# Moving the turn of a group's attention outputs to the end of its TensorE slot

## The chip, the cores and the metric

The kernel runs on one core of one Trainium2 chip. The metric is the device time of one execution, in microseconds. Three timed runs of the kernel before gave 2330.95, 2331.63 and 2331.65 us; the median is 2331.63 us.

## The reference, cut to what matters

The input is 16 batches of 512 tokens with 256 features in float32. Four residual layers follow each other, each behind a layer norm: a spectral layer, a mixture of experts, an attention with a position bias, and the same mixture of experts again. The change lies in the third, the attention:

```python
qkv = x @ W_in + b_in                                   # [16, 512, 768]
q, k, v = (split(t) for t in jnp.split(qkv, 3, axis=-1))   # 16 heads of 16
scores = jnp.einsum('bhqd,bhkd->bhqk', q, k) / sqrt(16)
attn = jax.nn.softmax(scores + bias, axis=-1)
out = jnp.einsum('bhqk,bhkd->bhqd', attn, v)
out = out.transpose(0, 2, 1, 3).reshape(b, s, e)
x = x + out @ W_out + b_out
```

## The kernel before

The attention stage works through 16 batches. A batch has four groups of four heads, and a group has eight **slots**, so a batch has 32 slots, t = 0 to 31. A slot is one piece of code, written out for each engine in `slot(b, kind, t)` inside the engine's own block; each engine runs its slots in program order, and semaphores tie the engines together. Nothing is planned at run time: the order of the statements in `slot` is the order of the instructions.

What TensorE (PE) does in a slot, in this order:

- `score` (L1688): two matmuls, the scores of two heads for one block of 128 queries, into two banks `b_s_ps`. It waits (`max_done`) until VectorE has finished with the first score bank of the slot before.
- `score_T` (L1701, L1708): the transposed scores of the group 13 slots behind, with the bias added by eight small matmuls out of a table (`b_table`), into `b_t_ps`. The width of these eight varies from slot to slot.
- `weigh` (L1727), in every odd slot: the probabilities by V, summed in one bank `b_o_ps` over the four odd slots of a group. The first of a group (slots 25, 1, 9, 17) also waits (`o_scaled`) until VectorE has read the last group out of that bank.
- the **turn of the group's outputs** (L1742), in slots 24, 0, 8 and 16: four transposes of `b_o_sb`, a copy of `b_o_ps` that ScalarE makes (L1535) as the last work of its slot before, back into `b_o_ps`, so that tokens are rows. It waits on `o_taken`, ScalarE's copy, and signals `o_turned`.
- use of the one bank `b_misc`: half a projection (`project_rows` L1674, six matmuls of 256 columns, or `project_qk` L1663, three matmuls of 512 columns), or a turn of other rows (L1653, L1760). The table `USES` says in which slots: slot 24 has the second half of `qk1`, slot 0 the first half of `qk2`, slot 8 the turn `oT0`, slot 16 the second half of `v1`, and slot 17 the turn `xT1`.

What VectorE (DVE) does in a slot, in this order: for each of the two score banks it adds the bias and takes the maximum (L1581, a custom instruction with a short read of its accumulator behind it, which signals `max_done`); in slots 24, 0, 8 and 16 it then waits for `o_turned` and normalises the group (`b_recip` L1590, `b_o_tok` L1598, which signals `o_scaled`), and forms the group's maxima (L1607, L1610, L1614), which SyncE carries through DRAM; then it takes projections out of `b_misc` (V in slots 12 and 16, L1622; the output in slots 28 and 31, L1630), and works on the norms of the next batch.

ScalarE (ACT) does the two exponentials of a slot (L1529), the copy of `b_o_ps` (L1535), and empties `b_misc` of q, k and turned rows (L1504, L1513, L1517, L1543). GpSimd splits numbers into two float16 parts, and SyncE issues the DMAs.

The first batch has no groups behind it in slots 0, 8 and 16. Behind the last batch come slots without scores (kind `end`), which finish the last groups. In the last batch slot 24 has no projection.

Of the kernel before, what the change touches and what calls it, by code (L numbers as in the profile page):

```python
# [15 lines left out]
P = 128  # L16
# [1220 lines left out]
def position_attention(nc, C):  # L1237
# [4 lines left out]
    QT = S // P  # L1242
# [3 lines left out]
    GROUP = SLOTS // (H // HG)  # L1246
    TABLE = C.TABLE
    xres, ident = C.xres, C.ident
# [9 lines left out]
    with ExitStack() as ctx:  # L1258
        def sb(name, shape, dt=F32):
            return ctx.enter_context(nc.sbuf_tensor(f"b_{name}", shape, dt))  # L1260

        def sem(name):
            return ctx.enter_context(nc.semaphore(f"b_{name}"))
# [3 lines left out]
        o_ps = ctx.enter_context(nc.psum_tensor("b_o_ps", [P, S], F32))  # L1267
# [19 lines left out]
        o_sb = sb("o_sb", [P, S])  # L1287
# [16 lines left out]
        o_taken = sem("o_taken")  # L1304
        o_turned = sem("o_turned")
# [13 lines left out]
        SCORE_T, WEIGH, TURN, NORM = 13, (17, 19, 21, 23), 24, 24  # L1319
# [14 lines left out]
        def turns_before(b, kind, use):  # L1334

            base = {"first": 2, "mid": 4 * b, "last": 4 * b, "end": 4 * b - 2}[kind]
            return base + [u for u in TURNS if u in names[kind]].index(use)
# [15 lines left out]
        def part_of(kind, t, use):  # L1353

            return USES[use].index(t) if use in names[kind] and t in USES[use] else None

        def taken_in(kind, t, use):

            return use in names[kind] and t == USES[use][-1]

        def batch_of(b, kind, i):

            return b if i >= 2 else b + 1

        def lags(kind, t, delay):

            return not (kind == "first" and t < delay) and not (kind == "end" and t >= delay)

        def of_group(kind, t, delay):

            return (t - delay) % GROUP == 0 and lags(kind, t, delay)
# [9 lines left out]
        with nc.Block() as block:  # L1381
# [263 lines left out]
            def _(pe):  # L1645
                def free_misc(b, kind, use):
                    need(pe, misc_free, uses_before(b, kind, use))
# [8 lines left out]
                def project_qk(b, kind, i, k):  # L1656
                    if k == 0:
                        free_misc(b, kind, f"qk{i}")
                    if i < 2:
                        pe.wait_ge(rows_split, 2 * turns_before(b, kind, f"xT{k}") + 2)  # L1660
                    at, par = (i % 2) * D + (i // 2) * P, batch_of(b, kind, i) % 2
                    for n, (w, xT) in enumerate(((w_in_hi, xT_hi), (w_in_lo, xT_hi), (w_in_hi, xT_lo))):
                        ins = pe.matmul(misc[:, :], w[:, k, at:at + P], xT[par][:, k, :], start=(k == 0 and n == 0),  # L1663
                                        stop=(k == KD - 1 and n == 2))
                    if k == KD - 1:
                        ins.then_inc(misc_done, 1)
# [12 lines left out]
                def score(b, t):  # L1679

                    T = b * SLOTS + t
                    g, hp, qt = t // GROUP, t % GROUP // QT, t % QT
                    if t % GROUP == 0:
                        pe.wait_ge(stack_in[g], READ * (b + 1))
                    need(pe, max_done, T * 2 - 1)
                    for e in range(2):
                        rows = slice(HALF * e, HALF * e + R_CLIP)
                        pe.matmul(bank(s_ps, e, t)[:, :], stacks[0][rows, g, hp, qt * P:(qt + 1) * P], stacks[1][rows, g, hp, :],  # L1688
                                  start=True, stop=True).then_inc(s_done, 1)

                def score_T(b, t):

                    v = (t - SCORE_T) % SLOTS
                    V = b * SLOTS + (t - SCORE_T)
                    g, kt, hp = v // GROUP, v % GROUP // 2, v % 2
                    if v % GROUP == 0:
                        pe.wait_ge(max_in[g], MAX_READ * (b + (1 if t >= SCORE_T else 0)))
                    need(pe, exp_done, V * 2 - 1)
                    for e in range(2):
                        rows = slice(HALF * e, HALF * e + R_END)  # L1700
                        pe.matmul(bank(t_ps, e, t)[:, :], stacks[1][rows, g, hp, kt * P:(kt + 1) * P], stacks[0][rows, g, hp, :],  # L1701
                                  start=True, stop=False)
                    for c in range(4):
                        for e in range(2):
                            h = HG * g + 2 * hp + e
                            rows, cols = slice(HALF * e, HALF * (e + 1)), slice(32 * c, 32 * (c + 1))
                            at, width = 8 * kt + 2 * c + S - A * (h + 1), A * (h + 1)
                            ins = pe.matmul(bank(t_ps, e, t)[cols, 0:width], eye2[rows, :], table[rows, at:at + width],  # L1708
                                            start=False, stop=True, tile_position=(HALF * e, 32 * c))
                            if c == 3:  # L1710
                                ins.then_inc(t_done, 1)

                def weigh(b, kind, t, kt):

                    g = group_of(t, WEIGH[kt])
                    n = b * 4 + (t - WEIGH[kt]) // GROUP
                    pe.wait_ge(exp_done, n * (2 * GROUP) + 4 * (kt + 1))
                    if n == 0 and kt == 0:
                        pe.wait_ge(v_const, 2)
                    if kt == 0:  # L1720
                        need(pe, o_scaled, n)
                    if g == 0 and kt % 2 == 0:

                        pe.wait_ge(misc_free, uses_before(b, kind, f"v{kt // 2}") + 1)
                    for h in range(HG):
                        at = (g * HG + h) * (HD + 1)
                        ins = pe.matmul(o_ps[32 * h:32 * (h + 1), :], v_sb[:, kt, at:at + 32], probsT[:, kt, h, :],  # L1727
                                        start=(kt == 0), stop=(kt == QT - 1), tile_position=(0, 32 * h))
                    ins.then_inc(pv_done, 1)

                def slot(b, kind, t):
                    if kind != "end":
                        score(b, t)
                    if lags(kind, t, SCORE_T):
                        score_T(b, t)
                    for kt in range(QT):
                        if of_group(kind, t, WEIGH[kt]):
                            weigh(b, kind, t, kt)
                    if of_group(kind, t, TURN):
                        pe.wait_ge(o_taken, b * 4 + (t - TURN) // GROUP + 1)  # L1740
                        for qt in range(QT):
                            ins = pe.transpose(o_ps[:, qt * P:(qt + 1) * P], o_sb[:, qt * P:(qt + 1) * P], ident[:, :])  # L1742
                        ins.then_inc(o_turned, 1)
                    for j in range(2):
                        i = part_of(kind, t, f"v{j}")
                        if i is not None:
                            project_rows(b, kind, f"v{j}", j, i, (xT_hi[b % 2], xT_lo[b % 2]),
                                         (w_in_hi[:, :, 2 * D:3 * D], w_in_lo[:, :, 2 * D:3 * D]))
                        i = part_of(kind, t, f"out{j}")
                        if i is not None:  # L1750
                            if i == 0:
                                pe.wait_ge(rows_split, 2 * turns_before(b, kind, "oT1") + 2)
                            project_rows(b, kind, f"out{j}", j, i, (oT_hi, oT_lo), (w_out_hi, w_out_lo))
                        if taken_in(kind, t, f"xT{j}"):
                            turn_x(b, kind, j)
                        if taken_in(kind, t, f"oT{j}"):
                            free_misc(b, kind, f"oT{j}")
                            pe.wait_ge(o_scaled, b * 4 - 2 + 2 * j)
                            for qt in range(QT):
                                ins = pe.transpose(misc[:, qt * P:(qt + 1) * P], o_tok[:, qt, j * P:(j + 1) * P], ident[:, :])  # L1760
                            ins.then_inc(misc_done, 1)
                    for i in range(4):
                        k = part_of(kind, t, f"qk{i}")
                        if k is not None:
                            project_qk(b, kind, i, k)

                pe.wait_ge(C.eye2_ready, 4)
                pe.wait_ge(C.rows_in, 16 * 8)
# [640 lines left out]
```

## Time and profile before

| | before |
|---|---|
| timed runs, median of 3 | 2331.63 us (2330.95 to 2331.65) |
| the profiled execution's own time | 2332.36 us |
| its span, first to last instruction | 2330.6 us |
| TensorE busy | 2107.9 us, 90% |
| VectorE busy | 1818.3 us, 78% |
| ScalarE busy | 1288.5 us, 55% |
| mean granted TensorE clock | 0.957 |

The profile is of one execution. Its own time is 1.8 us more than its span. Busy shares are means over stages with different limits: the attention stage lies between about 900 and 1913 us of the span, and from 1020 to 1860 us it repeats itself every 59.8 us, once per batch. A share of the span therefore says little here; the timeline of one such period says more. The chain that ended last, as the page gives it, follows the last stage, the second mixture of experts, and does not reach back into the attention.

### The profile page before, as it was taken

Reading aid. Unit: us, or ns where it says so; the run is one execution under the profiler, and the core shown is the slowest. Engines: PE = TensorE matmul, PEld = TensorE weight load, DVE = VectorE, ACT = ScalarE, POOL = GpSimd, SP = SyncE. Lnnn points to the kernel's source line nnn. Section 1 sums busy time; section 2 is a strip of 40 time slices with the busy share of each in tenths; the row PEclk is TensorE's granted clock in tenths of the full one; section 3 lists DMA queues with packets and bytes.
Section 4 is the critical chain, followed back from the end, with each engine's and each line's share of the span. In section 5 each row is a group of like instructions: output and inputs, shape, how many; then the busy total and the mean of one; then the engine's idle time right before and its main releaser. Section 6 shows DMA issues by size and latency. Waiting matters only on the chain. (4 is left out here: it accounts for less than half of the span.)

```text
span 2330.6 us, 49506 instructions
## 1 busy us (share of the span) xinstructions
PE 2107.9 (90%) x15981; PEld 985.0 (42%) x15981; DVE 1818.3 (78%) x5652; ACT 1288.5 (55%) x2656; POOL 782.9 (34%) x830
## 2 busy tenths in 40 slices
PE   4599899939899997999999999999999956999998
PEld 4588557714344442233333333333333323444443
DVE  6699346558798886788888888888888827888886
ACT  6655245313233342688888888888888742333332
POOL 3444112113333444233333333333333112333343
PEclk8799999969999998899999999999999977999999
DMA  7000000040000000111111111111111110000000
GB/s 224 1 0 0 1 1 1 1 144 1 1 1 2 1 1 28 48 48 48 44 48 48 48 46 47 47 46 45 46 47 46 39 39 10 18 27 18 27 18 28
DMA packets 87299, 77.71 MB, mean 33 GB/s; under 512 B 32574, under 2 KB 77470, under 8 KB 86446
## 3 DMA queue, kind: packets, MB, share of 16 engines
q1 hardware_dynamic: 87094, 75.13, 10.7%
q8 instruction: 110, 1.80, 0.3%
q14 instruction: 95, 0.78, 0.1%
HBM read 49.34 MB, written 25.73 MB: 32 GB/s over the span
## 5 line engine op out<-in xcount | busy, mean ns | idle before, releaser
L1581 DVE CUSTOM_DVE_ANT_0 b_biased<-b_s_ps,b_bias_tab 128x512 bf16<-128x512 f32 x1024 | 665.5, 687 | 122.5 <-PE b_s_ps L1688 114.1
L1529 ACT ACTIVATE b_probsT<-b_t_ps,b_s_unscale 128x512 f32<-128x512 f32 x1024 | 646.8, 685 | 185.9 <-PE b_t_ps L1708 182.8
L1990 ACT ACTIVATE part_f<-experts__f,gscaled_f 128x256 f32<-128x256 f32 x512 | 214.1, 469 | 430.9 <-PE experts__f L2247 423.5
L2247 PE MATMUL experts__f<-w_hi_f,xT_hi_f 128*128 128x512 f16 x1024 | 393.3, 384 | 5.8 <-DVE acc_f L2107 5.8
L2247 PE MATMUL experts__f<-w_lo_f,xT_hi_f 128*128 128x512 f16 x1024 | 391.7, 382 | 0.0
L2247 PE MATMUL experts__f<-w_hi_f,xT_lo_f 128*128 128x512 f16 x1024 | 391.2, 382 | 0.0
L1943 POOL TENSOR_TENSOR pair_f<-part_f 128x512 f32<-128x512 f32 x128 | 167.1, 1305 | 443.5 <-ACT part_f L1990 436.6
L1727 PE MATMUL b_o_ps<-b_probsT,b_v_sb 128*32 128x512 f32 x2048 | 273.6, 606 | 0.8 <-ACT b_probsT L1529 0.4
L2107 DVE SCALAR_TENSOR_TENSOR acc_f<-experts__f,gscaled_f,acc_f 128x256 f32<-128x256 f32 x384 | 185.8, 484 | 69.3 <-PE experts__f L2247 53.8
L1688 PE MATMUL b_s_ps<-b_stacks 48*128 48x512 f16 x1024 | 203.7, 395 | 21.6 <-DVE b_q_max L1581 12.8
L1701 PE MATMUL b_t_ps<-b_stacks 52*128 52x512 f16 x1024 | 196.7, 381 | 5.3 <-ACT b_probsT L1529 3.5
L1463 POOL TENSOR_TENSOR b_parts<-b_xn,b_zero 128x512 f16<-128x512 f32 x62 | 64.4, 1038 | 380.9 <-ACT b_xn L1513 310.0
L1688 PEld LDWEIGHTS b_s_ps<-b_stacks 48*128 48x128 f16 x1024 | 49.3, 93 | 279.1 <-DVE b_q_max L1581 197.7
L1708 PE MATMUL b_t_ps<-b_table,b_eye 64*32 64x32 f16 (+7 forms) x4096 | 162.2, 287 | 0.0
L2247 PEld LDWEIGHTS experts__f<-w_hi_f,xT_hi_f 128*128 128x128 f16 x1024 | 100.4, 98 | 125.1 <-DVE acc_f L2107 9.2
L2247 PEld LDWEIGHTS experts__f<-w_hi_f,xT_lo_f 128*128 128x128 f16 x1024 | 100.9, 99 | 123.4 <-issue 4.1
L2247 PEld LDWEIGHTS experts__f<-w_lo_f,xT_hi_f 128*128 128x128 f16 x1024 | 100.9, 99 | 97.0 <-issue 3.3
L1708 PEld LDWEIGHTS b_t_ps<-b_table,b_eye 64*32 64x32 f16 x4096 | 57.4, 89 | 192.8 <-issue 192.8
L2041 DVE TENSOR_SCALAR xn_f<-xres,mv_f,rstd_f 128x256 f32<-128x256 f32 (+1 forms) x128 | 89.3, 757 | 21.0 <-POOL rstd_f L1937 21.0
L386 POOL TENSOR_TENSOR h_filt<-h_filt,h_product 128x224 f32<-128x224 f32 x96 | 73.4, 765 | 78.4 <-ACT h_product L402 66.6
L1946 POOL TENSOR_TENSOR rest_f<-pair_f 128x256 f32<-128x256 f32 x128 | 93.2, 728 | 16.8 <-POOL pair_f L1943 0.4
L1581 DVE DVE_READ_ACCUMULATOR2_ANT b_q_max<- 128x1 f32 x1024 | 85.1, 83 | 0.0
(269 smaller groups left out, 3577.4 us busy)
## 6 DMA issues: line engine op xcount, KB each, us to landing
b_stacks<-b_q_parts SPq DMA_DIRECT2D x384, 32.0 KB, 1.8
b_stacks<-b_k_parts SPq DMA_DIRECT2D x384, 32.0 KB, 1.8
xres<-in_x_dram SPq DMA_DIRECT2D x16, 512.0 KB, 4.3
b_q_parts<-b_parts SPq DMA_DIRECT2D x32, 256.0 KB, 2.0
b_k_parts<-b_parts SPq DMA_DIRECT2D x32, 256.0 KB, 2.0
out_dram<-xres SPq DMA_DIRECT2D x16, 512.0 KB, 2.9
b_bias_tab<-b_ext SPq DMA_DIRECT2D x1, 4352.0 KB, 12.8
b_stacks<-in_few_dram SPq DMA_DIRECT2D x1, 2048.0 KB
```

What stands on the lines that cost most here:

```text
L1529: act.activation(probsT[:, kt, 2 * hp + e, :], bank(t_ps, e, t)[:, :], ACT.Exp, scale=s_unscale[:, 0:1]).then_inc(exp_done, 1)
L1581: dve.tensor_tensor_reduce(out=biased[:, t % 2, e, :], in0=bank(s_ps, e, t)[:, :], in1=bias_tab[:, window * S:(window + 1) * S], scale=1.0 ...
L1688: pe.matmul(bank(s_ps, e, t)[:, :], stacks[0][rows, g, hp, qt * P:(qt + 1) * P], stacks[1][rows, g, hp, :], start=True, stop=True).then_in ...
L1701: pe.matmul(bank(t_ps, e, t)[:, :], stacks[1][rows, g, hp, kt * P:(kt + 1) * P], stacks[0][rows, g, hp, :], start=True, stop=False)
L1708: ins = pe.matmul(bank(t_ps, e, t)[cols, 0:width], eye2[rows, :], table[rows, at:at + width], start=False, stop=True, tile_position=(HALF ...
L1727: ins = pe.matmul(o_ps[32 * h:32 * (h + 1), :], v_sb[:, kt, at:at + 32], probsT[:, kt, h, :], start=(kt == 0), stop=(kt == QT - 1), tile_p ...
L1943: pool.tensor_tensor(pair[:, b, :, :], part[:, b, 0:2, :], part[:, b, 2:4, :], ALU.add).then_inc(pair_ready, 1)
L1946: pool.tensor_tensor(rest[:, b, :], pair[:, b, 0, :], pair[:, b, 1, :], ALU.add).then_inc(rest_ready, 1)
L1990: act.activation(part[:, j % 2, e - 4, :], main[n][:, h * D:(h + 1) * D], ACT.Copy, scale=gscaled[:, par, j, e:e + 1]).then_inc(scalar_fre ...
L2041: dve.tensor_scalar(xn[:, j, :], xres[:, bass.ds(G * TG + j, 1), :].rearrange("p a d -> p (a d)"), mv[:, j, 0:1], rstd[:, j:j + 1], ALU.su ...
L2107: dve.scalar_tensor_tensor(acc[:, j, :], main[n][:, h * D:(h + 1) * D], gscaled[:, par, j, e:e + 1], acc[:, j, :] if e else x_tile, ALU.mu ...
L2247: ins = pe.matmul(main[n][:, :], xs[:, par, j, k, :], ws[:, k, n * 512:(n + 1) * 512], start=(m == 0), stop=(m == 3 * KD - 1))
```

## The change

In the function `slot` of TensorE's block the five lines that turn a group's outputs move from ahead of the uses of `b_misc` to behind them. No instruction is added or removed, no wait is added or removed, and no other engine's program changes.

```diff
                     for kt in range(QT):
                         if of_group(kind, t, WEIGH[kt]):
                             weigh(b, kind, t, kt)
-                    if of_group(kind, t, TURN):
-                        pe.wait_ge(o_taken, b * 4 + (t - TURN) // GROUP + 1)
-                        for qt in range(QT):
-                            ins = pe.transpose(o_ps[:, qt * P:(qt + 1) * P], o_sb[:, qt * P:(qt + 1) * P], ident[:, :])
-                        ins.then_inc(o_turned, 1)
                     for j in range(2):
                         i = part_of(kind, t, f"v{j}")
...
                     for i in range(4):
                         k = part_of(kind, t, f"qk{i}")
                         if k is not None:
                             project_qk(b, kind, i, k)
+                    if of_group(kind, t, TURN):
+                        pe.wait_ge(o_taken, b * 4 + (t - TURN) // GROUP + 1)
+                        for qt in range(QT):
+                            ins = pe.transpose(o_ps[:, qt * P:(qt + 1) * P], o_sb[:, qt * P:(qt + 1) * P], ident[:, :])
+                        ins.then_inc(o_turned, 1)
```

TensorE's instructions at slot 24 (here of the first batch). `b_o_ps<-ident,b_o_sb` is the turn of the group's outputs, `b_misc<-b_xT_...` the second half of the projection `qk1`, and `b_s_ps<-b_stacks` the scores of slot 25:

```order
 L1708 MATMUL b_t_ps<-b_table,b_eye 32x256
-L1742 MATMUL b_o_ps<-ident,b_o_sb 128x128 [waits b_o_taken]
-L1742 MATMUL b_o_ps<-ident,b_o_sb 128x128 x3
 L1663 MATMUL b_misc<-b_xT_hi,b_w_in_hi 128x512 [waits b_rows_split]
 L1663 MATMUL b_misc<-b_xT_hi,b_w_in_lo 128x512
 L1663 MATMUL b_misc<-b_xT_lo,b_w_in_hi 128x512
+L1764 MATMUL b_o_ps<-ident,b_o_sb 128x128 [waits b_o_taken]
+L1764 MATMUL b_o_ps<-ident,b_o_sb 128x128 x3
 L1688 MATMUL b_s_ps<-b_stacks 128x512 [waits b_max_done]
 L1688 MATMUL b_s_ps<-b_stacks 128x512
```

The turn stood ahead of the three matmuls of the projection and now stands between them and the scores of the next slot. Slot 0 has the same pattern, with the first half of `qk2`, and slot 16 with six matmuls of 256 columns.

TensorE's instructions at slot 8. `b_misc<-ident,b_o_tok` is the other turn, `oT0`:

```order
 L1708 MATMUL b_t_ps<-b_table,b_eye 32x512
-L1742 MATMUL b_o_ps<-ident,b_o_sb 128x128 [waits b_o_taken]
-L1742 MATMUL b_o_ps<-ident,b_o_sb 128x128 x3
-L1760 MATMUL b_misc<-ident,b_o_tok 128x128 [waits b_o_scaled,b_misc_free]
-L1760 MATMUL b_misc<-ident,b_o_tok 128x128 x3
+L1755 MATMUL b_misc<-ident,b_o_tok 128x128 [waits b_o_scaled,b_misc_free]
+L1755 MATMUL b_misc<-ident,b_o_tok 128x128 x3
+L1764 MATMUL b_o_ps<-ident,b_o_sb 128x128 [waits b_o_taken]
+L1764 MATMUL b_o_ps<-ident,b_o_sb 128x128 x3
 L1688 MATMUL b_s_ps<-b_stacks 128x512 [waits b_max_done]
```

Here the two turns, of four transposes each, change places. On VectorE, ScalarE, GpSimd and SyncE the order is the same before and after.

## Rows read from the trace of the kernel before

**Rows 1.** The page, busy time of the engines over the whole span.
```profile
PE 2107.9 (90%) x15981; PEld 985.0 (42%) x15981; DVE 1818.3 (78%) x5652; ACT 1288.5 (55%) x2656; POOL 782.9 (34%) x830
```

**Rows 2.** Windows, one period: length, busy PE, PEld, DVE, ACT, POOL; PEclk, DMA, GB/s.
```profile
1439.36:1499.16 59.80, 58.23 (x620) 20.09 (x618) 51.45 (x165) 48.24 (x77) 21.10 (x19) 1.00 0.17 47
```

**Rows 3.** Timeline from slot 24 (start, length, work [idle before]).
```profile
1439.90 0.30 PE L1708 MATMUL b_t_ps<-b_table,b_eye 64*32 64x224 f16 x8
1440.36 0.65 PE L1742 MATMUL b_o_ps<-ident,b_o_sb 128*128 128x128 f32 x4 [0.15 <-ACT b_o_sb L1535]
1440.85 0.38 PE L1663 MATMUL b_misc<-b_xT_hi,b_w_in_hi 128*128 128x512 f16 x1
1441.16 0.25 DVE L1590 RECIPROCAL b_recip<-b_o_ps 128x16 f32<-128x16 f32 x1
...
1441.59 0.39 PE L1688 MATMUL b_s_ps<-b_stacks 48*128 48x512 f16 x2
...
1442.33 1.06 PE L1727 MATMUL b_o_ps<-b_probsT,b_v_sb 128*32 128x512 f32 x8
...
1443.16 0.08 DVE L1581 DVE_READ_ACCUMULATOR2_ANT b_q_max<- 128x1 f32 x1
...
1443.33 0.39 PE L1688 MATMUL b_s_ps<-b_stacks 48*128 48x512 f16 x2
...
1443.87 0.30 PE L1708 MATMUL b_t_ps<-b_table,b_eye 64*32 64x224 f16 x8
...
1444.11 0.28 PE L1674 MATMUL b_misc<-b_w_out_hi,b_oT_hi 128*128 128x256 f16 x1
```

**Rows 4.** Timeline from slot 0 to the scores of slot 2.
```profile
1454.91 0.66 PE L1742 MATMUL b_o_ps<-ident,b_o_sb 128*128 128x128 f32 x4
...
1456.07 0.25 DVE L1590 RECIPROCAL b_recip<-b_o_ps 128x16 f32<-128x16 f32 x1
...
1458.00 0.08 DVE L1581 DVE_READ_ACCUMULATOR2_ANT b_q_max<- 128x1 f32 x1
...
1458.14 0.39 PE L1688 MATMUL b_s_ps<-b_stacks 48*128 48x512 f16 x2
```

**Rows 5.** Timeline from slot 8 to the scores of slot 10.
```profile
1469.85 0.66 PE L1742 MATMUL b_o_ps<-ident,b_o_sb 128*128 128x128 f32 x4 [0.20 <-ACT b_o_sb L1535]
...
1470.34 0.60 PE L1760 MATMUL b_misc<-ident,b_o_tok 128*128 128x128 f32 x4
...
1470.54 0.26 DVE L1590 RECIPROCAL b_recip<-b_o_ps 128x16 f32<-128x16 f32 x1
...
1472.55 0.08 DVE L1581 DVE_READ_ACCUMULATOR2_ANT b_q_max<- 128x1 f32 x1
...
1472.72 0.39 PE L1688 MATMUL b_s_ps<-b_stacks 48*128 48x512 f16 x2
```

**Rows 6.** Timeline from slot 16 to the scores of slot 18.
```profile
1484.59 0.66 PE L1742 MATMUL b_o_ps<-ident,b_o_sb 128*128 128x128 f32 x4 [0.21 <-ACT b_o_sb L1535]
...
1485.39 0.25 DVE L1590 RECIPROCAL b_recip<-b_o_ps 128x16 f32<-128x16 f32 x1
...
1486.57 0.65 DVE L1622 TENSOR_TENSOR b_v_sb<-b_misc,b_b_v 128x512 f32<-128x512 f32 x1
...
1487.52 0.66 PE L1653 MATMUL b_misc<-ident,b_xn 128*128 128x128 f32 x4
...
1487.74 0.08 DVE L1581 DVE_READ_ACCUMULATOR2_ANT b_q_max<- 128x1 f32 x1
...
1488.11 0.39 PE L1688 MATMUL b_s_ps<-b_stacks 48*128 48x512 f16 x2
```

**Rows 7.** Timeline, slot 22: TensorE's longest wait of the period.
```profile
1496.66 0.39 PE L1663 MATMUL b_misc<-b_xT_hi,b_w_in_hi 128*128 128x512 f16 x1 [0.62 <-ACT b_turned L1543]
```

**Rows 8.** Timeline behind the last batch: a turn that VectorE waits for.
```profile
1871.82 0.66 PE L1742 MATMUL b_o_ps<-ident,b_o_sb 128*128 128x128 f32 x4
...
1872.51 0.26 DVE L1590 RECIPROCAL b_recip<-b_o_ps 128x16 f32<-128x16 f32 x1 [0.45 <-PE b_o_ps L1742]
```

## The prediction

> **What bounds the kernel now.** I read the page first, then the busy times by window, then the timeline of one batch of the attention, engine by engine, since the change touches TensorE's order there and nothing else.
>
> The page [rows 1] puts TensorE at 90% and VectorE at 78% of the span: a mean over stages. The windows [rows 2] show the stage that counts: it repeats every 59.80 us, TensorE is busy for 58.23 us of these (97%), VectorE for 51.45 us (86%), ScalarE for 48.24 us, and the granted clock is 1.00, the 2.4 GHz level. So TensorE bounds the period with next to no room, and VectorE is a close second. What the share does not tell is that the two are locked together slot by slot: TensorE may not start the scores of slot t+1 before VectorE has emptied the first score bank of slot t. So the reader should compare, at the start of each slot's scores, the end of that VectorE read with the start of the matmul.
>
> Where VectorE is what TensorE waited for, the distance is 0.06 us: the read ends at 1458.00 + 0.08 = 1458.08 and the scores of slot 2 start at 1458.14 [rows 4]. In the slots behind the other turns the distance is 0.09 us at slot 26 (1443.24 to 1443.33) [rows 3], 0.09 us at slot 10 (1472.63 to 1472.72) [rows 5] and 0.29 us at slot 18 (1487.82 to 1488.11) [rows 6]. Less the 0.06 us, VectorE's slack at the scores two slots behind a turn is 0.03, 0, 0.03 and 0.23 us for the turns of slots 24, 0, 8 and 16. VectorE is just in time there, because those are the slots in which it also normalises a group and forms its maxima.
>
> Is the turn itself waited for? The reciprocal starts 0.03 us behind a turn's end where VectorE had been idle for it (1872.48 to 1872.51) [rows 8]. In the period it starts 0.15 us behind the turn's end in slot 24 (1441.01 to 1441.16) [rows 3], 0.50 us in slot 0 (1455.57 to 1456.07) [rows 4], 0.03 us in slot 8 (1470.51 to 1470.54) [rows 5] and 0.14 us in slot 16 (1485.25 to 1485.39) [rows 6]. So the turn is never far ahead of its reader.
>
> **The change, part by part.** It removes a short wait of TensorE and puts work ahead of something that VectorE waits for.
>
> What goes: TensorE's wait for ScalarE's copy. The row of the turn marks 0.15 us of it in slot 24, 0.20 in slot 8 and 0.21 in slot 16 [rows 3, 5, 6], none in slot 0 [rows 4]. These marks count from a modelled end. From start to start the wait is a little longer: the eight table matmuls of 224 columns take 0.24 us until a projection starts behind them (1443.87 to 1444.11), and the turn came 0.46 us behind the same start (1439.90 to 1440.36) [rows 3], so 0.22 us can be had where the mark says 0.15. I add the same 0.07 to the others, hence 0.27 for slot 8 and, more cautiously, 0.26 for slot 16. The copy has long arrived when the turn now comes, so the turn itself doesn't wait.
>
> What comes: the turn starts later by the work now ahead of it, less what was won. A half projection holds TensorE from its first matmul at 1440.85 to the next scores at 1441.59, 0.74 us [rows 3]; of this the spacing of the last matmul to the next scores is perhaps 0.09 us more than that of two of its matmuls, so the turn can follow after 0.65 to 0.74 us. The same for the six matmuls in slot 16. The other turn in slot 8 takes 0.49 us (1469.85 to 1470.34) [rows 5]. A turn takes 0.65 us to its end, and 0.03 us more to the reciprocal.
>
> - Slot 24: the projection starts at 1440.36 - 0.22 = 1440.14, the turn at 1440.79 to 1440.88, the reciprocal at 1441.47 to 1441.56 instead of 1441.16: 0.31 to 0.40 us late. Less the slack of 0.03, the scores of slot 26 are 0.28 to 0.37 us late; I take 0.33.
> - Slot 0: no wait is won, so the turn moves from 1454.91 to 1455.56 to 1455.65, the reciprocal from 1456.07 to 1456.25 to 1456.34, 0.18 to 0.27 us. The slack is nothing; I take 0.23.
> - Slot 8: the other turn starts at 1469.58, the turn at 1470.07, the reciprocal at 1470.76 instead of 1470.54, 0.22 us late. Less 0.03 it is 0.19; I take 0.20.
> - Slot 16: the projection starts at 1484.33, the turn at 1484.98 to 1485.07, the reciprocal at 1485.67 to 1485.76 instead of 1485.39, 0.28 to 0.37 us late. Less 0.23, 0.05 to 0.14; I take 0.11. A second path gives the same: V is taken behind it on VectorE, until 1487.22, and TensorE's turn `xT1`, which needs that bank, starts at 1487.52 [rows 6], 0.24 us of slack behind the 0.06.
>
> What is queued behind the reciprocal on VectorE: the normalisation, the maxima, in slot 16 the taking of V, and then the bias work of the next slot, whose first read lets TensorE go on to the slot after that. All of it is in program order and has no idle time in it, so the lateness passes through whole. `weigh` of the next slot waits for the normalisation too, which before ended well ahead of it; it takes 1.00 us to the next scores (1442.33 to 1443.33) [rows 3] and, let go a little earlier than they, decides nothing.
>
> Why this stays lost: behind the late scores TensorE works without a gap, so the whole period moves, and VectorE's own next start (1443.91 in slot 26) moves with the scores. The one longer wait of the period, 0.62 us at slot 22 for ScalarE's copy of turned rows [rows 7], could only swallow it if ScalarE were not late too; it is fed by TensorE's earlier slots, so I count nothing. What TensorE wins, 0.22, 0.27 and 0.26 us, is only an earlier start of the scores of slots 25, 9 and 17, and is then waited away at the next ones.
>
> The sum per period is 0.33 + 0.23 + 0.20 + 0.11 = 0.87 us. Slots 0, 8 and 16 have a moved turn in 15 batches (the first has no group behind it), and so does slot 24 (the last has no projection there): 15 x 0.87 = 13.1 us. The slots behind the last batch add nothing I can see: VectorE is idle there. By the ends of the terms the sum is 15 x 0.72 = 10.8 to 15 x 0.98 = 14.7 us. Against the profiled execution, 2332.36 us, this is 2345.4; that execution lies 0.7 us over the median of the runs, so against 2331.63 us I forecast 2344.7 us.
>
> A rule speaks to how soon a turn can follow a projection. The row shows the reverse order only: a projection starts 0.49 us behind the turn's start [rows 3]. The Trainium skill, "TensorE: Matmul & The Clock Gate", section "The mechanism", says that a weight load runs beside matmuls in flight only where their row groups differ; both use all 128 rows here. By it the turn's first load would stand open behind the projection, and the turn would start at the later ends above, for a sum of about 14.7 us and 2346.3 us; were loads always hidden it would be the earlier ends, 10.8 us and 2342.4 us.
>
> **The rivals.**
>
> *TensorE keeps what it wins.* If VectorE's lateness were hidden, the gain would be 15 x (0.22 + 0.27 + 0.26) = 11.3 us, and the time 2320.4 us, faster. For it: TensorE is the busiest engine by far [rows 2], and the wait on ScalarE goes. Against it: slack of 0.03 us or none at three of four places.
>
> *The two cancel.* The lateness falls in part into waits that TensorE has anyway, above all the one of slot 22 [rows 7]. If the 0.62 us there took up all that slots 0, 8 and 16 lose (0.54 us), only slot 24's 0.33 would stay, 5 us; with a projection that closes up a little better it would be within 4.7 us of before: about 2334.
>
> *VectorE has no slack anywhere.* If the slack that I subtract isn't there, and the lateness of the reciprocal counts whole (0.36 + 0.23 + 0.22 + 0.33 = 1.14), the loss is 15 x 1.14 = 17 us, 2348.7 us; with a turn whose own start is waited for as well, up to 15 x 1.5 = 22 us, 2354 us. For it: VectorE is busy for 86% of the period [rows 2], so a lateness may meet other work of it that is just in time.
>
> **How the numbers follow.** The forecast has a chance of 0.62, the slower rival 0.15, the cancelling 0.12, the faster 0.11. A measurement of this kernel tells 0.2%, 4.7 us, from no change. Forecast and slower rival are all slower by more than that; half of the cancelling is; so slower 0.80, same 0.08, faster 0.12. The range reaches from the cancelling to the middle of the slower rival: 2334 to 2352 us. The likeliest case's own is 2342 to 2347 us.
>
> **What would show it.** In the profile after: no idle time of TensorE ahead of the turn; the reciprocal marked as released by TensorE's turn in all four slots, with 0.2 to 0.5 us of idle time each, where before it had none; the scores of slots 26, 2 and 10 exactly 0.06 us behind VectorE's read, with idle time of TensorE in front of them; a period of about 60.7 us instead of 59.8; and the clock still at 1.00. I am wrong if the scores two slots behind a turn come no later than before against the slot's start, or if the period shrinks.

## The result: slower by 0.78%, of which two thirds come from GpSimd

The changed kernel took 2349.69 us (median of 6 runs, 2346.77 to 2350.71), the kernel before 2331.29 us (6 runs) in the same comparison. The ratio is 1.0078, with a 95% interval from 1.0065 to 1.0091: 18 us slower, between 15 and 21. I had forecast 13.1 us. The direction and the range held, but that the sum came this near is luck: two errors of opposite sign stand in it, as the runs below show.

Busy times and a window over one period of the kernel after (columns as in [rows 1] and [rows 2], which they answer to):

```profile
PE 2109.0 (90%) x15981; PEld 989.1 (42%) x15981; DVE 1830.8 (78%) x5652; ACT 1284.9 (55%) x2656; POOL 782.6 (33%) x830
1448.55:1509.58 61.03, 58.28 (x620) 20.26 (x617) 52.32 (x165) 48.00 (x77) 21.10 (x19) 1.00 0.16 46
```

The period grew from 59.80 to 61.03 us, and 15 x 1.23 is 18.5 us. In the two profiled executions the 14 periods between the first batch and the last take 17.5 us more, and the whole span 17.1 us more (2347.7 against 2330.6): the loss is in the periods. TensorE is as busy as before (58.28 against 58.23 us), so it waits longer; the clock is still 1.00. VectorE, however, is **busier** by 0.87 us with the same instructions. Nothing in my working allowed for that, and it is where to look.

The timeline of the kernel after from slot 24 on, which answers to [rows 3] (POOL is GpSimd):

```profile
1449.32 0.39 PE L1663 MATMUL b_misc<-b_xT_hi,b_w_in_hi 128*128 128x512 f16 x1
...
1449.76 0.38 PE L1663 MATMUL b_misc<-b_xT_lo,b_w_in_hi 128*128 128x512 f16 x1
1449.77 0.57 PEld L1764 LDWEIGHTS b_o_ps<-ident,b_o_sb 128*128 128x128 f32 x4
1449.98 0.60 PE L1764 MATMUL b_o_ps<-ident,b_o_sb 128*128 128x128 f32 x4
...
1450.62 0.26 DVE L1590 RECIPROCAL b_recip<-b_o_ps 128x16 f32<-128x16 f32 x1 [0.18 <-PE b_o_ps L1764]
...
1451.33 0.17 DVE L1607 TENSOR_SCALAR b_max_cols<-b_q_max 128x16 f16<-128x16 f32 x1
...
1451.46 1.04 POOL L1463 TENSOR_TENSOR b_parts<-b_xn,b_zero 128x512 f16<-128x512 f32 x1 [2.92 <-ACT b_xn L1517]
1451.52 1.00 DVE L1610 SCALAR_TENSOR_TENSOR b_max_cols<-b_q_max,b_max_cols 128x16 f16<-128x16 f32 x1
1451.56 1.06 PE L1727 MATMUL b_o_ps<-b_probsT,b_v_sb 128*32 128x512 f32 x8 [0.23 <-DVE b_o_tok L1598]
...
1453.59 0.39 PE L1688 MATMUL b_s_ps<-b_stacks 48*128 48x512 f16 x2 [0.97 <-DVE b_q_max L1581]
```

Three things are to be seen. The turn now has no wait, and the reciprocal waits for it: 0.18 us. `weigh` waits 0.23 us for the normalisation. And L1610, an operation on 128x16 numbers, takes 1.00 us: it starts 0.06 us behind GpSimd's L1463 and ends at 1452.52, right behind GpSimd's end at 1452.50. It is so in every batch but the first and the last: 14 times L1610 takes 1.00 us and ends 0.03 us behind GpSimd. (It belongs to VectorE's slot 24, but runs after TensorE has begun the scores of slot 25, so its cost shows in slot 25.) TensorE then waits 0.97 us for the scores of slot 26. In the kernel before, the same two instructions stood like this:

```profile
1442.07 0.18 DVE L1610 SCALAR_TENSOR_TENSOR b_max_cols<-b_q_max,b_max_cols 128x16 f16<-128x16 f32 x1
1442.55 1.04 POOL L1463 TENSOR_TENSOR b_parts<-b_xn,b_zero 128x512 f16<-128x512 f32 x1 [3.20 <-ACT b_xn L1517]
```

The change moved the two towards each other. The projection `qk1` ends earlier, so ScalarE takes it and GpSimd splits it earlier (L1463 from 3.19 to 2.91 us behind the start of slot 24), and the late turn makes VectorE reach L1610 later (from 2.71 to 2.97 us). Before, L1610 had ended 0.30 us ahead of GpSimd's start; now it comes second.

By the distances between the starts of the scores (medians over the traced periods, in us):

| slots | before | after | difference | forecast |
|---|---|---|---|---|
| 24 and 25 | 3.97 | 5.04 | +1.07 | +0.33 |
| 0 and 1 | 4.06 | 4.28 | +0.22 | +0.23 |
| 8 and 9 | 4.03 | 4.15 | +0.12 | +0.20 |
| 12 and 13 | 4.20 | 3.95 | -0.25 | 0 |
| 16 and 17 | 4.52 | 4.56 | +0.04 | +0.11 |

### The profile page after: what moved, and what is told of

The parts are those of the page before. It is cut to its first block and busy times, and to the rows that moved or that the text cites. A ratio compares the mean times of both kernels' runs of the same rounds, so it can differ in the third digit from the quotient of the medians.

```text
span 2347.7 us, 49506 instructions
## 1 busy us (share of the span) xinstructions
PE 2109.0 (90%) x15981; PEld 989.1 (42%) x15981; DVE 1830.8 (78%) x5652; ACT 1284.9 (55%) x2656; POOL 782.6 (33%) x830
## 5 line engine op out<-in xcount | busy, mean ns | idle before, releaser
L1943 POOL TENSOR_TENSOR pair_f<-part_f 128x512 f32<-128x512 f32 x128 | 166.8, 1303 | 444.0 <-ACT part_f L1990 436.7
L1463 POOL TENSOR_TENSOR b_parts<-b_xn,b_zero 128x512 f16<-128x512 f32 x62 | 64.4, 1039 | 399.6 <-ACT b_xn L1513 333.1
```

The costliest lines, as they stand in the source:

```text
L1943: pool.tensor_tensor(pair[:, b, :, :], part[:, b, 0:2, :], part[:, b, 2:4, :], ALU.add).then_inc(pair_ready, 1)
```

## The experiments

Theory A: L1610 of slot 24 is held by GpSimd's instruction, and that costs 0.82 us a period beyond the lateness of the turn. Theory B: the loss is plain lateness, spread over the four turns. Rival C: L1610 is long for a reason of VectorE's own.

**The turn moved in slot 24 alone.**

```diff
-                    if of_group(kind, t, TURN):
+                    if of_group(kind, t, TURN) and not (t == 24):
                         pe.wait_ge(o_taken, b * 4 + (t - TURN) // GROUP + 1)
...
                             project_qk(b, kind, i, k)
+                    if of_group(kind, t, TURN) and (t == 24):
+                        pe.wait_ge(o_taken, b * 4 + (t - TURN) // GROUP + 1)
...
```

> The turn moved in slot 24 alone; in slots 0, 8 and 16 it stands where it was. Theory A (a collision): the turn being later costs 0.24 us a period, and on top VectorE's L1610 of slot 24 lasts 1.00 instead of 0.18 us, because it now falls beside GpSimd's L1463; together 1.06 us a period, 15.9 us in 15 batches: about 2347 us. Theory B (plain lateness, spread over the four turns, 1.22 us a period over four places): 0.3 us a period here, 4.6 us: about 2336 us.

Measured: 2347.33 us against 2331.33, ratio 1.0066 (1.0049 to 1.0083). L1610 of slot 24 lasts 1.00 us in 14 batches, and by the medians no slots but 24 and 25 have another length than before.

**The turn moved in slots 0, 8 and 16.** The same two conditions, the other way round.

> The turn moved in slots 0, 8 and 16; in slot 24 it stands where it was. Theory A: +0.22 in slots 0 and 1, +0.12 in 8 and 9, +0.04 in 16 and 17, and -0.25 in slots 12 and 13, sum +0.13 us a period, 2 us: about 2333 us, and no L1610 longer than 0.18 us. Theory B: 0.9 us a period, 13.8 us: about 2345 us.

Measured: 2333.78 us, ratio 1.0010 (1.0000 to 1.0019), and no L1610 over 0.18 us. The two runs cut the loss in two, 16 us for one of the four places and 2 us for the other three. Theory B is out.

**The changed kernel, with GpSimd waiting for the maxima.** The turn stays where the change put it; only the collision goes.

```diff
                     need(pool, written[side], 16 * (nb * 2 + i // 2))
+                    if i == 1:
+                        pool.wait_ge(max_ready, 4 * b + 3)
```

> The changed kernel, but GpSimd begins the split of qk1 (L1463 of slot 24) only when VectorE has finished the maxima (max_ready). Theory A: L1610 is back at 0.18 us, the period is 0.82 us shorter, 12.3 us less than the changed kernel: about 2337.4 us, still 6 us over the kernel before. Rival C (L1610 is long for a reason of VectorE's own, its operands or its semaphore): it stays at 1.00 us and the time at 2349.7 us.

Measured: 2337.83 us, ratio 1.0027 (1.0017 to 1.0037). Its timeline in slot 25:

```profile
1445.89 0.17 DVE L1612 SCALAR_TENSOR_TENSOR b_max_cols<-b_q_max,b_max_cols 128x16 f16<-128x16 f32 x1
...
1446.76 1.04 POOL L1465 TENSOR_TENSOR b_parts<-b_xn,b_zero 128x512 f16<-128x512 f32 x1 [3.85 <-DVE b_max_turned L1616]
```

L1612 is the old L1610, at 0.17 us again, and slots 24 and 25 take 1.96 + 2.25 = 4.21 us, 0.24 over the kernel before. An added wait on GpSimd, with nothing else touched, made the changed kernel 12 us faster. Rival C is out: VectorE's own program and operands are the same in both.

**Control: the kernel before with that wait.**

> Control: the kernel before with the same added wait of GpSimd. All theories: L1463 started 0.06 us behind the end of the maxima there anyway, so nothing moves: 2331.3 us, within 2 us.

Measured: 2331.41 us, ratio 0.9995 (0.9985 to 1.0004). The wait is worth nothing by itself.

**Which instructions are held? L1610 with one input.**

```diff
-                        dve.scalar_tensor_tensor(max_cols[:, 1, :, :, :], q_max[:, g % 2, :, :, :], 1.0 / UNIT,
-                                                 max_cols[:, 0, :, :, :], ALU.mult, ALU.subtract).then_inc(max_split, 1)
+                        dve.tensor_scalar(max_cols[:, 1, :, :, :], q_max[:, g % 2, :, :, :], 1.0 / UNIT, None,
+                                          ALU.mult).then_inc(max_split, 1)
```

> The changed kernel, with L1610 as a tensor_scalar of one SBUF input instead of a scalar_tensor_tensor of two; the low part of the maxima is then not subtracted, so that part of the computation is changed. Theory A1 (only an instruction that reads two SBUF tensors, or one like the norm L1567, is held by GpSimd's work): L1610 lasts 0.17 us and the time is about 2337.4 us. Theory A2 (any VectorE instruction on SBUF beside L1463 is held): it lasts 1.0 us and the time stays at 2349.7 us.

Measured: 2349.40 us, ratio 1.0078 (1.0061 to 1.0095). The one-input form is held just as long, 1.00 us in slot 25, so two inputs are not needed for it, and A1's forecast failed. Its clause "or one like the norm L1567" would have fitted, though: the norm is a tensor_scalar of one SBUF input too, and I had not counted the new L1610 as its like. That **any** instruction on SBUF is held, A2, is too wide as well, by the next run.

**A collision made in the kernel before, in slot 0.** TensorE, VectorE and ScalarE are as before; GpSimd gets one more instruction.

```diff
+                    if kind != "first":
+                        pool.wait_ge(misc_free, uses_before(b, kind, "qk2"))
+                        pool.wait_ge(o_scaled, 4 * b - 2)
+                        pool.tensor_tensor(oT_lo[:, 0, :].rearrange("p (a d) -> p a d", a=2),
+                                           b_o[:, :].unsqueeze(1).broadcast_to([P, 2, D]),
+                                           zero[:, 0:1].unsqueeze(1).broadcast_to([P, 2, D]), ALU.add).then_inc(idle_step, 1)
+                        pool.wait_ge(idle_step, b)
                     split(b, kind, 2)
```

> The kernel before, with one extra GpSimd tensor_tensor of 128x512 (float32 in, float16 out, into a buffer unused at that time) in slot 0, let go by the normalisation of that slot, so that it starts just ahead of VectorE's L1610. TensorE's order is that of before. Theory A: L1610 of slot 0 goes from 0.18 to about 1.0 us, VectorE has no slack there, and the loss is 0.8 us x 15 = 12 us: about 2343 us. Rival C (L1610 was long for a reason of VectorE's own): L1610 stays at 0.18 us and the time at 2331.3 us.

Measured: 2329.61 us, ratio 0.9997 (0.9988 to 1.0007). I had expected 2343. The timeline tells why it missed:

```profile
1458.01 0.18 DVE L1618 SCALAR_TENSOR_TENSOR b_max_cols<-b_q_max,b_max_cols 128x16 f16<-128x16 f32 x1
1458.04 1.05 POOL L1475 TENSOR_TENSOR b_oT_lo<-b_b_o,b_zero 128x512 f16<-128x512 f32 x1 [12.10 <-DVE b_o_tok L1606]
1458.22 0.21 DVE L1622 STREAM_TRANSPOSE b_max_turned<-b_max_cols 128x32 f16<-128x32 f16 x1
1458.49 0.69 DVE L1589 CUSTOM_DVE_ANT_0 b_biased<-b_s_ps,b_bias_tab 128x512 bf16<-128x512 f32 x1
```

GpSimd started 0.03 us behind the instruction it was meant to hold (L1618, the old L1610). The one that comes first is not held: L1618 kept its 0.18 us. And the transpose L1622 and the bias work, which begin while GpSimd is at it, keep their 0.21 and 0.69 us. So it is not a tie on all of VectorE's work.

**The same instruction 0.45 us earlier.**

```diff
-                        pool.wait_ge(o_scaled, 4 * b - 2)
+                        pool.wait_ge(recip_done, 4 * b - 2)
```

> The kernel before with the extra GpSimd instruction in slot 0 again, now let go by the reciprocal instead of the normalisation, so that it starts about 0.45 us earlier and runs when VectorE reaches L1607, a tensor_scalar (the last such run missed L1610 by 0.03 us). Theory A (an instruction of VectorE on SBUF that starts beside a GpSimd tensor_tensor lasts until that ends): L1607 of slot 0 goes from 0.17 to about 0.85 us, there is no slack, and the loss is 0.7 us x 15 = 10 us: about 2341 us. Rival C: nothing is held, 2331 us.

Measured: 2342.25 us against 2332.50, ratio 1.0045 (1.0030 to 1.0059). Slot 0 of one batch:

```profile
1098.13 1.04 POOL L1475 TENSOR_TENSOR b_oT_lo<-b_b_o,b_zero 128x512 f16<-128x512 f32 x1 [11.63 <-DVE b_recip L1598]
...
1098.37 0.84 DVE L1615 TENSOR_SCALAR b_max_cols<-b_q_max 128x16 f16<-128x16 f32 x1
```

L1615 (the old L1607, 0.17 us) starts second and ends at 1099.21, right behind GpSimd's end at 1099.17; in all 15 batches it takes 0.84 us and ends 0.03 us behind. Slot 1 grew from 2.00 to 2.67 us and no other slot moved. One instruction on an engine that is idle for two thirds of the time, in a buffer that nobody reads at that time, costs 10 us; 0.45 us later it costs nothing.

**A collision that the kernel before has.** L1478, GpSimd's longest instruction in the attention, ran beside VectorE's norm L1567 in slot 11. It moves to the end of GpSimd's batch.

```diff
-                    pool.wait_ge(xn_ready, b * 4 + 4)
-                    pool.tensor_tensor(xres[:, bass.ds(b * QT, QT), :], xres[:, bass.ds(b * QT, QT), :],
-                                       b_o[:, :].unsqueeze(1).broadcast_to([P, QT, D]), ALU.add).then_inc(preadded, 1)
                     if kind != "last":
...
                         split(b, kind, 1)
+                    pool.wait_ge(xn_ready, b * 4 + 4)
+                    pool.tensor_tensor(xres[:, bass.ds(b * QT, QT), :], xres[:, bass.ds(b * QT, QT), :],
+                                       b_o[:, :].unsqueeze(1).broadcast_to([P, QT, D]), ALU.add).then_inc(preadded, 1)
```

> The kernel before, with only the adding of the output bias (L1478, 2.37 us of GpSimd) moved to the end of GpSimd's batch, away from VectorE's norm L1567 of slot 11. Theory A: the pair of L1567 lasts 0.72 instead of 1.11 us, of which TensorE gets back about 0.25 us a period in slots 12 and 13: about 2327.5 us. Rival C: L1567 is as long as before and the time the same.

Measured: 2324.17 us against 2332.50, ratio 0.9961 (0.9947 to 0.9975). I had expected 2327.5. In the kernel before, the pair of norms takes 1.12 us. By the trace the first of the two takes 0.79 us and ends 0.15 us behind GpSimd's end (1417.00); the second follows with its usual 0.40:

```profile
1414.63 2.37 POOL L1478 TENSOR_TENSOR xres<-xres,b_b_o 128x1024 f32<-128x1024 f32 x1
1416.36 1.12 DVE L1567 TENSOR_SCALAR b_xn<-xres,b_mv,b_rstd 128x256 f32<-128x256 f32 x2
```

and with L1478 moved it takes, some 10 us earlier in the trace:

```profile
1405.64 0.73 DVE L1567 TENSOR_SCALAR b_xn<-xres,b_mv,b_rstd 128x256 f32<-128x256 f32 x2
```

Slots 12 and 13 give back 0.09 + 0.20 us, the period is 59.57 us, and the 14 middle periods together are 3.7 us shorter. Another part came in the first batch, which I had not foreseen: 57.25 us against 62.41. In the runs above that leave L1478 in its place the first batch took between 60.8 and 62.6 us, so 3.5 us of it at least are the edit's. GpSimd reaches L1478 early there, and L1607 of slot 8 falls beside it, in the kernel before too:

```profile
928.51 2.34 POOL L1478 TENSOR_TENSOR xres<-xres,b_b_o 128x1024 f32<-128x1024 f32 x1
...
928.97 1.92 DVE L1607 TENSOR_SCALAR b_max_cols<-b_q_max 128x16 f16<-128x16 f32 x1
```

With L1478 moved no L1607 is longer than 0.18 us.

This run also bears on the -0.25 us in slots 12 and 13 of the changed kernel. The other turn `oT0` now stands first in slot 8, so GpSimd gets its rows sooner: counted from the start of slot 8, L1478 starts at 5.61 instead of 5.74 us. VectorE's norms come 0.12 us later. So they run into a shorter rest of L1478, 0.85 instead of 1.12 us for the pair.

**Is there a better order? The maxima later.** VectorE's slack in the slot behind a turn was what failed, so L1607, L1610 and L1614 move into a function `maxima`, called behind the first bias work of the next slot. The turn stands where the kernel before has it.

```diff
                                                      accum_out=q_max[:, g % 2, e, hp, qt:qt + 1]).then_inc(max_done, 1)
+                            if e == 0 and t % GROUP == 1 and T > GROUP:
+                                maxima(T // GROUP - 1)
...
-                    if of_group(kind, t, GROUP):
...
```

> The kernel before, with VectorE's maxima (L1607, L1610, L1614) moved behind the first bias work of the next slot, so that TensorE is let go 0.6 us earlier in slots 26, 2, 10 and 18. If VectorE's slack binds only in slot 2 (0.20 us of waiting), the gain is 0.2 us a period, 3 us: about 2328 us. Rival: the maxima now collide with GpSimd's work (L1610 longer than 0.2 us), and the time is 2331 us or more.

Measured: 2344.85 us, ratio 1.0058 (1.0041 to 1.0074): the rival came true. The two groups that took 176 and 165 ns on average before, over 13 batches:

```profile
L1577 DVE SCALAR_TENSOR_TENSOR b_max_cols<-b_q_max,b_max_cols 128x16 f16<-128x16 f32 x52 | 19.9, 383 | 1.8
L1574 DVE TENSOR_SCALAR b_max_cols<-b_q_max 128x16 f16<-128x16 f32 x52 | 17.5, 337 | 0.0
```

L1577 is held in slot 9 (by the split of `oT0`, 1.00 us) and L1574 in slot 25 (0.84 us). These cost 0.48 us in slot 10 and 0.53 us in slot 26. Slot 1 did lose its wait, 2.00 to 1.79 us.

**With ScalarE's copy early as well.** The copy L1535 stands between the two exponentials of its slot, so the turn in its old place need not wait.

```diff
                                            scale=s_unscale[:, 0:1]).then_inc(exp_done, 1)
+                            if copies and e == 0:
+                                copy_out(n)
...
```

> As the run before, and ScalarE's copy for the turn (L1535) stands between the two exponentials of its slot instead of behind them, so that TensorE's turn, in its old place, does not wait for it. If the waits of 0.22, 0.27 and 0.26 us go whole: 11 us less than the run before, about 2317 us. Rival: ScalarE idles for the weighing matmuls ahead of the copy and hands that on to the exponentials: no gain or a loss, 2328 us or more.

Measured: 2333.30 us, ratio 1.0011 (1.0001 to 1.0020), 16 us more than expected and not by the rival's reason. The waits went (slot 8 from 2.18 to 1.90 us), but held instructions took much of it back: L1573, the norm in slot 11, now 1.42 us a pair, and L1583 in slot 25, 0.89 us. Slots 12 and 26 are 0.31 and 0.58 us longer than in the kernel before.

**The same with GpSimd kept away.** The splits of `oT0` and `qk1` wait for the maxima, and L1478 is late.

> The run with late maxima and the early copy, with GpSimd kept off VectorE's short instructions: the splits of oT0 and of qk1 wait for the maxima, and the adding of the output bias to the residual (L1478) moves to the end of GpSimd's batch. If collisions ate that run's gain (L1573 in slot 11, L1583 in slot 25), slot 12 goes from 2.04 to 1.64 us, 13 from 2.47 to 2.2 and 26 from 2.12 to 1.53: a period of 58.6 us and about 2313 us. Rival: VectorE or ScalarE is the bound of these slots anyway: 2328 us or more.

Measured: 2317.57 us against 2332.50, ratio 0.9933 (0.9916 to 0.9949), the fastest kernel here: 15 us under the kernel before. Its groups that answer to the two above are short again, 175 and 170 ns on average.

In the profiled execution the 14 middle periods are 8.1 us shorter together and the first batch 5.4 us. The median period is 59.14 us, where I expected 58.6, and they scatter from 58.70 to 61.20 us: slots 12, 13 and 26 came as expected (1.64, 2.27 and 1.54 us), but slots 15 and 31 lost 0.13 us each by the median, for a reason that stays open.

**The change where VectorE has slack and nothing collides.** The changed kernel with late maxima, GpSimd's two waits and the late L1478; ScalarE's copy stands in its old place.

> The change on a kernel in which VectorE has slack and no collisions: the changed kernel, with late maxima, GpSimd's two waits and the late L1478 as in the other run, and ScalarE's copy in its old place. If VectorE's lateness alone was what cost, the change now pays 0.22 to 0.27 us in three slots. I expect it not to: the weighing of the next slot waits for the normalisation, so the period is only about 0.3 us shorter by the late maxima and 0.25 us by the late L1478: about 2323 us, 10 us over the run with the early copy.

Measured: 2327.52 us, ratio 0.9978 (0.9968 to 0.9989); 4 us more than expected. In the profiled execution the gain is in the first batch, 58.78 us; the 14 middle periods sum to 838.1 us, as in the kernel before (838.0). In slot 25:

```profile
1439.38 1.07 PE L1735 MATMUL b_o_ps<-b_probsT,b_v_sb 128*32 128x512 f32 x8 [0.23 <-DVE b_o_tok L1620]
```

What TensorE wins ahead of the turn it waits for here: `weigh` may not overwrite `b_o_ps` before the normalisation has read it, and that stands behind the turn. Slots 24 and 25 take 1.96 + 2.04 = 4.00 us, against 3.97 in the kernel before and 3.76 with the early copy. No run has just this kernel with the turn and the copy both in their old places. The nearest is the run with late maxima alone: against it the late turn loses 0.18 us in slots 0 and 1 (4.03 against 3.85) and 0.03 in slots 24 and 25, and wins 0.09 in slots 8 and 9 (3.94 against 4.03). So it still doesn't pay as a whole, by slots that no run isolates.

## Why the prediction was right in sign and wrong in its sum

**TensorE's wait on ScalarE goes, 0.22, 0.27 and 0.26 us.** Right. In slot 24 the projection now starts 0.77 us behind the scores, where the turn started 1.00 us behind (0.23 us won), and the turn has no idle time ahead of it. The scores of slots 25, 9 and 17 come 0.27, 0.27 and 0.32 us earlier.

**How soon the turn follows.** Right for its start: 0.66 us behind the first matmul of the projection, at the early end of 0.65 to 0.74, and 0.22 us behind the last (1449.76 to 1449.98). The length was mis-sized: the turn lasts 0.60 us there, not 0.65, and the reciprocal starts 0.64 us behind the turn's start (1449.98 to 1450.62), not 0.68. So the reciprocal is late by less than I had in three of four slots: by the medians 0.26 us in slot 24 (forecast 0.31 to 0.40), 0.22 in slot 0 (0.18 to 0.27), 0.16 in slot 8 (0.22) and 0.22 in slot 16 (0.28 to 0.37). VectorE is idle for the turn in all four, as forecast, but for 0.18, 0.14, 0.12 and 0.14 us and not 0.2 to 0.5. The rule that I set beside it did not hold here: the turn's weight loads begin at 1449.77, 0.01 us behind the start of a matmul on the same 128 rows, and left no gap. The sentence that I took stands in the Trainium skill, "TensorE: Matmul & The Clock Gate", section "The mechanism"; the same section says that a load into the background weight buffer is pulled ahead of matmuls in flight as well, and these rows agree with that.

**VectorE's slack of 0.03, 0, 0.03 and 0.23 us, and TensorE waiting two slots on.** Right, as far as the lateness of the turn goes, for three slots. Without the collision the scores came 0.24, 0.22, 0.12 and 0.04 us late (forecast 0.33, 0.23, 0.20, 0.11). For slots 24, 0 and 8 that is the reciprocal's lateness less the slack, within 0.01 us, and in slots 26, 2 and 10 the scores start 0.06 us behind VectorE's read, after idle time of TensorE, as forecast. In slot 16 the slack should have swallowed the whole 0.22 us. It swallowed 0.18, and the scores of slot 18 start 0.10 us behind the read, so something else ends last there; the second path, by V and `xT1`, is not shown to be it. `weigh` does wait for the normalisation in the changed kernel, 0.10 to 0.23 us in slots 1, 9, 17 and 25. It decides nothing there, since the scores behind it wait for VectorE all the same; in the last run, where the maxima had moved, it did.

**"All of it is in program order and has no idle time in it, so the lateness passes through whole."** This step failed. I took the lengths of VectorE's instructions as fixed. They hang on what GpSimd does at that moment, and I had not looked at GpSimd at all: its rows of slot 24 would have shown L1463 starting 0.30 us behind the end of L1610, and the working itself had one of them moving 0.2 us ahead and the other 0.3 us back. That such a meeting is dear stood in the same trace, in the 1.92 us of one L1607 and in the 1.12 us of the norms. The held L1610 costs 0.82 us in 14 batches, 11.5 us, and was missing from the sum. With it the period is 61.03 us, not the 60.7 that I gave as a sign.

**Slots 12 and 13.** Missed the other way: 0.25 us a period is given back, where the norms collide less. "Why this stays lost" looked for TensorE's waits that could swallow the lateness, and only at slot 22; what swallowed some of it was a held instruction of VectorE that got shorter.

Put together: 0.24 + 0.22 + 0.12 + 0.04 - 0.25 = 0.37 us a period, 5.6 us in 15, where I had 13.1; the run without the collision shows 6 us. Then 11.5 us that I did not know of: 17 us, and 18 measured. The rival "VectorE has no slack anywhere" gave 17 us, but by a mechanism that no run shows.

Two slips of arithmetic changed nothing that matters: the low ends 0.28 + 0.18 + 0.20 + 0.05 make 0.71, not 0.72, and by the rivals' own chances slower has 0.83, same 0.06 and faster 0.11.

## What to carry to other kernels

An instruction's length in the trace belongs to its neighbours too. Where a change shifts VectorE against GpSimd by a few tenths of a microsecond, list the GpSimd instructions within a microsecond of VectorE's short ones on the path, before and after the shift; a wait added to the engine with time to spare can be the cheapest cure. And where a wait is to be covered by other work, follow the waited-for result to all of its readers: here the normalisation and the weighing behind it needed the turn soon. Of the two places that were tried for the turn the one ahead of the projection was the better as a whole; what helped was to make its input earlier and to keep GpSimd away.

## What the runs showed of the hardware

- VectorE's L1610 (two SBUF inputs, 128x16), a tensor_scalar of 128x16 float32 to float16 and the norm L1567 (tensor_scalar, 128x256 float32) are held when they start while a GpSimd tensor_tensor runs. The two of 128x16 end 0.03 us behind GpSimd's end, the norm 0.15 us behind it. A transpose of 128x32 float16 (0.21 us) and the custom bias instruction, with one input in PSUM (0.69 us), are not held. The one of VectorE that comes first keeps its time: L1618 with a GpSimd start 0.03 us behind its own took 0.18 us.
- GpSimd's work can be the one that is held. In the mixtures of experts of the kernel before, its L1943 takes 1.39 us (median of 43) where it starts with 0.26 us left of VectorE's L2122, which adds two SBUF tensors, and 1.26 us where VectorE is idle. With about 0.15 us left, beside L1618, little is seen of it: 1.05 us against 1.04.
- The Trainium skill, "SBUF — State Buffer", section "Who interferes with whom", has the rule: VectorE and GpSimd share a pair of ports. An instruction of VectorE in a two-port mode contends for it, and one with two SBUF inputs contends with a GpSimd instruction that reads SBUF; whoever issues first has the pair for its whole instruction, and the other blocks. The traces agree: held 1.00, 0.84 and 1.12 us for a pair of norms, not held 0.21 and 0.69 us. That the two tensor_scalar forms ran in a two-port mode, and that it is this pair of ports, no run here shows by itself.
